# Masked cross-attention: value products in bursts of four steps, with column sums in 32-column tiles

## What was changed

`NP`, the number of PT slots, goes from 4 to 8. The value products of four steps are issued together, after every fourth step, and not one step's after each step. The column sums of a pair are four matmuls on 32-column tiles and not two on 64-column tiles. ScalarE's and VectorE's copies wait for the value product of the step `NP` earlier, as before, which is now eight steps back.

```diff
-        NP = 4
+        NP, NV = 8, 4
         PT = A("PT", [128, NP, 512])
...
                     pe.wait_ge(*sums_diag[p])
-                    for h in range(2):
-                        m = pe.matmul(bank[vb][64 * h:64 * h + 64, 256:384], ONES[:, 0:64], DG[:, h, :], start=True,
+                    for row in range(0, 128, 32):
+                        m = pe.matmul(bank[vb][row:row + 32, 256:384], ONES[:, 0:32], DG[:, row // 64, :], start=True,
                                       stop=True)
                     m.then_inc(*sums_mm.up)
...
                         project(out_steps[g - 2])
                     if g % 8 == 2:
                         bg2(1)
-                    value(g - 2)
+                    if (g - 2) % NV == NV - 1:
+                        for v in range(g - 1 - NV, g - 1):
+                            value(v)
                 if g % 8 != 2:
                     bg2(1)
```

## The program it belongs to

```python
def _L1_xattn_ref(q, k, v, mask, Wq, Wk, Wv, Wo):      # q: 4 x 128 x 512, k = v = ctx: 4 x 2048 x 512
    H, d = 16, 32
    qh = (q @ Wq.T).reshape(B, Sq, H, d).transpose(0, 2, 1, 3)
    kh = (k @ Wk.T).reshape(B, -1, H, d).transpose(0, 2, 1, 3)
    vh = (v @ Wv.T).reshape(B, -1, H, d).transpose(0, 2, 1, 3)
    scores = jnp.einsum('bhqd,bhkd->bhqk', qh, kh)
    scores = jnp.where(mask[:, None, :, :], jnp.float32(-1e9), scores) * scale
    attn = jax.nn.softmax(scores, axis=-1)
    out = jnp.einsum('bhqk,bhkd->bhqd', attn, vh)
    out = out.transpose(0, 2, 1, 3).reshape(B, Sq, Hd)
    return out @ Wo.T
```

## Baseline

| what | value |
|---|---|
| median of 3 runs | 1761.82 us |
| the profiled execution, its own time / its span | 1760.35 us / 1758.9 us |
| busy over the span: TensorE / weight loads / VectorE / ScalarE | 1684.7 / 1274.4 / 1070.8 / 908.5 us |
| mean granted TensorE clock | 0.985 of full speed; 1.00 from 688 to 1270 us |
| value products (L1321): instructions, first and last start | 2048, from 689.0 to 1269.2 us |
| one value product, median | 0.273 us |
| chain of waits that ended last | TensorE 86%, VectorE 5%, ScalarE 4% |

### Its profile

How to read it: one execution, slowest core, us unless ns; L and a number is a source line. 1 busy time by engine, 2 the same in 40 slices (tenths; PEclk the granted TensorE clock), 3 DMA queues, 4 the chain that set the end, 5 groups by cost and what they waited for, 6 DMA issues and landing times.

```text
span 1758.9 us, 29329 instructions
## 1 busy us (share of the span) xinstructions
PE 1684.7 (96%) x11102; PEld 1274.4 (72%) x11102; DVE 1070.8 (61%) x2282; ACT 908.5 (52%) x1910; POOL 126.1 (7%) x75
## 2 busy tenths in 40 slices
PE   7999999998999999999999999999999987999998
PEld 5778888886878788777777777756545555777776
DVE  5777777774643325555555555588744435787865
ACT  6666667562154224444444454477623334676763
POOL 0000000000000011000100010000011102223213
PEclk9999999998999999999999999999999997999999
DMA  6332323214620399777867786778760033888852
GB/s 234 116 108 84 96 85 96 85 60 174 239 96 0 114 287 323 228 236 216 238 190 232 220 239 185 209 197 227 256 242 7 7 132 124 285 307 288 285 194 75
DMA packets 147259, 308.53 MB, mean 175 GB/s; under 512 B 11453, under 2 KB 101565, under 8 KB 135549
## 3 DMA queue, kind: packets, MB, share of 16 engines
q1 hardware_dynamic: 145564, 301.65, 53.4%
q0 software_dynamic: 1536, 4.76, 0.9%
HBM read 225.16 MB, written 81.22 MB: 174 GB/s over the span
## 4 chain that ended last, share of the span: by engine, by line
PE 86%; DVE 5%; ACT 4%; issue 2%; DMA 1%; DVEq 1%; SPq 0%; POOL 0%; ACTq 0%; POOLq 0%
PE bank L128 16%; PE bank L130 14%; PE bank L129 14%; PE bank L1299 7%; PE bank L1321 5%; PE bank L1675 4%; PE bank L1289 3%; PE bank L2199 3%; PE bank L2203 2%; PE bank L2200 2%; PE bank L2234 2%; PE bank L1768 2%; PE bank L1332 2%; ACT T L1818 1%; DVE WS L2514 1%
## 5 line engine op out<-in xcount | busy, mean ns | idle before, releaser
L1418 DVE CUSTOM_DVE_ANT_0 TT<-bank,MASK 128x512 f32<-128x512 f32 x256 | 174.7, 683 | 22.5 <-PE bank L1289 21.8
L1365 ACT ACTIVATE TT<-TT,MX 128x512 f32<-128x512 f32 x256 | 183.5, 722 | 0.2
L2514 DVE TENSOR_TENSOR WS<-EW,WS 128x1024 fp32r<-128x1024 f32 (+1 forms) x120 | 146.9, 1234 | 59.2 <-ACT WS L2345 58.2
L2345 ACT CAST WS<-EW 128x1024 fp32r<-128x1024 f32 (+1 forms) x144 | 139.1, 977 | 50.4 <-PE bank L2203 48.7
L1299 PE MATMUL bank<-IDN,TT 128*128 128x128 f32 x1024 | 159.9, 279 | 0.0
L128 PE MATMUL bank<-BCH,WKT 128*128 128x256 f32 x512 | 154.6, 302 | 4.3 <-DVE BCL L355 4.3
L1431 DVE COPY PT<-bank 128x512 f32<-128x512 f32 x128 | 88.3, 690 | 102.1 <-PE bank L1299 99.3
L130 PE MATMUL bank<-BCH,WKT 128*128 128x256 f32 x512 | 145.3, 284 | 0.0
L129 PE MATMUL bank<-BCL,WKT 128*128 128x256 f32 x512 | 145.1, 283 | 0.0
L1299 PEld LDWEIGHTS bank<-IDN,TT 128*128 128x128 f32 x1024 | 116.0, 140 | 33.0 <-issue 22.2
L1373 ACT COPY PT<-bank 128x512 f32<-128x512 f32 x128 | 75.3, 588 | 113.1 <-PE bank L1299 113.0
(11 more groups left out here) (333 smaller groups left out, 3831.3 us busy)
## 6 DMA issues: line engine op xcount, KB each, us to landing
EW<-in_ewg SPq DMA_DIRECT2D x48, 1024.0 KB, 6.1
KST<-tmp_k SPq DMA_DIRECT2D x43, 768.0 KB, 5.7
tmp_k<-EKH SPq DMA_DIRECT2D x128, 256.0 KB, 2.8
EW<-in_ewg SPq DMA_DIRECT2D x24, 768.0 KB, 4.4
CT<-in_ctxT SPq DMA_DIRECT2D x32, 512.0 KB, 3.5
CN<-in_ctxN SPq DMA_DIRECT2D x32, 512.0 KB, 3.5
BCT<-in_ctxT SPq DMA_DIRECT2D x32, 512.0 KB, 4.4
tmp_k<-EKL SPq DMA_DIRECT2D x64, 256.0 KB, 2.8
```

What stands on the lines that cost most here:

```text
L1365: act.activation(TT[:, n % 4, cs], TT[:, n % 4, cs], ACT.Exp, bias=MX[:, n % 4, 5:6], scale=SC1, accum_out=SUM[:, b % 2, h, kc:kc + 1]).th ...
L1418: dve.tensor_tensor_reduce(TT[:, sl, 512 * kc:512 * kc + 512], bank[(0, 1, 4)[g % 3]][:], MASK[:, b % 2, 512 * kc:512 * kc + 512], 1.0, NE ...
L2345: act.copy(WS[:, i % NR, 0, 0:n * w], EW[q % NE][:, at:at + n * w]).then_inc(*w_high.up)
L2514: dve.tensor_tensor(WS[:, i % NR, 1, 0:n * w], EW[q % NE][:, at:at + n * w], f(WS[:, i % NR, 0, 0:n * w]), ALU.subtract).then_inc(*w_low.up)
```

## On the chip

Faster: a run takes 2.9% less time than it did.

The changed kernel takes 1709.79 us (median of 4 runs, 1708.34 to 1715.05) against 1761.62 us before (median of 4 runs, 1760.24 to 1762.29): ratio 0.9712, 95% interval 0.969 to 0.9735. It is 51.8 us faster. The profiled execution took 1708.63 us, its span is 1707.3 us (before 1758.9).

The account below looks back on a forecast made before the run. TensorE was taken to bound this stage. Savings of 43 to 52 us beside the background, 10 in bare steps and 5 for the sums made about 58 us, giving 1704 us, range 1680 to 1732.

Parts of the forecast that it names:

- TensorE sets the pace in this stage: Masked cross-attention: TensorE was said to be the limit, busy in 119.24 of the last 120 us, VectorE in 97.41.
- A step in a burst needs about 0.2 us and not 0.36: Value products grouped in bursts: each step should need about 0.2 us instead of 0.36, estimated from the eight instructions' starts.
- Way in 0.09 to 0.17 us, way out 0.11, and the shorter step, in sum 0.36 to 0.43 us for a passage: Entering and leaving the 32-column value products: each of 192 removed passages should save 0.36 to 0.43 us.
- 43 to 52 us beside the background: Steps accompanied by the background stream of wide matmuls: 120 removed passages should save 43 to 52 us.
- Bare steps, 10 us of at most 14: The 95 steps without background matmuls: 10 us saved, at most 14, since VectorE works 1.03 us a step.
- Sums, 5 us, part of it hidden: Column sums losing their own tile shape: 32 times some 0.15 us, 5 us saved, part hidden in the bare steps.
- The other stages stay: Outside this stage: the other stages, like the order of copies and the projections, were to stay unchanged.
- The strongest way to the other side: Bursts at 0.36 us a step starve VectorE and ScalarE; 0.05 us lost per step gives 1775 us; slower had chance 0.04.
- Transfers were said to take back a little: Transfers fill 0.7 to 0.8 of the queues in this stage and may take back a little of the gain; no size.

## Afterwards

### Why the prediction was right, and where it was off

**The main cause.** The kernel is 51.8 us faster because TensorE changes between wide tiles and 32-column tiles once in four steps and not in every step. This was shown from both sides. With small full-width matmuls of zeros put between the steps of each burst, 192 in all, the changed kernel took 1793.17 us, 83.4 us more, with the slots and the order unchanged. With the same zeros in 32-column tiles it took 1720.18 us. Bursts of two steps, that is 128 passages taken away and not 192, gave 1724.35 us. The two kinds of zeros differ by 0.38 us each, of which at most 0.16 can be the load of the wider weights. A passage is one trip from wide tiles into 32-column tiles and back; of 256 in the stage the change leaves 64.

In the profile, TensorE's weight-load queue stood still 241 times before a group of value products with nothing to wait for, 56.1 us in all; after the change it was 22 times and 5.6 us, and 23 times and 5.5 us before the column sums that head half of the bursts. The Trainium skill, "TensorEngine Tiling (Array Packing)", Tiling Modes, says that a change of tiling mode drains TensorE while a change of tile within a mode does not; the two runs with zeros agree, at 0.43 and 0.05 us each.

**TensorE sets the pace in this stage.** Right. It was busy in all of the 459.9 us during which the projections of the context run in the background, and the passages taken away there came off the time in full: the stretch took 417.8 us afterwards, 42.1 less, where 120 times 0.33 us and 3 us for the sums make 42.6.

**A step in a burst needs about 0.2 us and not 0.36.** Right, and a little low: 0.217, from 1.01 us between the first of 32 products and the matmul behind them, where one step alone takes 0.36. The eight instructions of a step last 0.273 us each, so they overlap.

**Way in 0.09 to 0.17 us, way out 0.11, and the shorter step, in sum 0.36 to 0.43 us for a passage.** The mechanism was right, the size a little high. The score is followed by a wide matmul after 0.32 us, not after 0.23 as wide matmuls follow each other, so the way into the narrow tiles costs 0.08 us of the 0.40 that lay between score and product. The way out is 0.105 us, and a step is shorter by 0.143 where 0.16 was taken. A passage comes to 0.33 us. The forecast was 43 to 52 us beside the background, with about 3 us more for the sums there; 42.1 us came, the sums included.

**Bare steps, 10 us of at most 14.** In these 95 steps without background work 11.3 us came (128.6 to 117.3 us). The full price of a passage, 72 times 0.33 us or 24 us, doesn't come through. Here TensorE is no longer alone: it is busy 113.72 of 117.3 us, VectorE 100.70 (86%). The weight-load queue waits 19.0 us for results of VectorE and ScalarE, 9.7 of them in the transposes for VectorE's copies; before the change it was 11.1 us, 9.1 of them in the value products for the same copies. That is 8 of the missing 13 us; the rest isn't traced. So it was right that VectorE takes part of the gain. The bound of 14 us was not right: it set 1.18 us, a step without a pair's extra work, against 97.41 us of VectorE's work over 95 steps, and those 97.41 us belong to a window of 120 us and include that extra work. For the whole stretch it was 128.6 us against 103.37 of VectorE's, room for 25 us. That the 10 us counted came so close to 11.3 is in part luck.

**Sums, 5 us, part of it hidden.** Right: 0.15 us for each of 32 pairs by the timeline (1.38 us from the sums to the matmul behind the burst with 64-column tiles, 1.23 with 32-column tiles), 4.8 us. With the sums left in 64-column tiles the kernel took 1713.64 us, 3.9 more, with overlapping runs. Going from 64-column to 32-column tiles costs a passage too.

**The other stages stay.** This step missed by 2.3 us in the profiled executions. The stages behind last 491.8 us and not 489.5, and in their second 100 us the mean granted clock was 0.89 and not 0.93. No run tells why the clock falls elsewhere; that it costs there is read from TensorE's busy time, 2.7 us more for the same part. It is not this pair of executions alone: these stages last 488.9 to 489.9 us in the traces of the kernel before, of the one with eight slots alone and of the one with wide zeros, and 490.8 to 493.7 in the traces of the four kernels that are faster. Why they are longer there stays open.

**The strongest way to the other side** was that a burst runs at 0.36 us a step and starves the other engines. A step in a burst took 0.217 us. In the bare steps ScalarE's copies waited 22.3 us for the transposes where it had been 35.0. VectorE did wait longer for the scores over the whole stage, 35.5 us and not 21.8, at no cost where TensorE alone set the pace. Eight slots without bursts took 1761.22 against 1762.36 us, no difference, so the deeper buffer on its own neither helps nor hurts. Transfers were said to take back a little; in the profiled execution of the changed kernel TensorE waits for none of them in this stage.

**The sum.** About 58 us were forecast and 51.6 came in the spans. The 58 were 43, 10 and 5, so the lower end of the 43 to 52 us went in, without a reason given; with the middle it would have been about 62. Beside the background 43 us and some 3 for the sums were counted, and 42.1 came: 3.9 too much, since a passage gave 0.33 us and not 0.36. The bare steps with the other 2 us for the sums gave 0.7 less than counted. The stages before gave 0.5, and the stages behind took 2.3 back.

### What to carry to other kernels

Look in the timeline for instructions in narrow tiles that stand alone between wide ones. Where the start of the next one is later than the columns explain and the idle time has no releaser, group them: here each passage taken away gave 0.33 us where TensorE was the limit, at the price of four more slots of buffer. Keep all that stands in such a group in one tile shape, small helpers like column sums too, even if that means more instructions. A matmul of another width that slips into the group costs the whole passage again: 0.43 us here for a full-width matmul that streams 32 columns.

### What the runs showed of the hardware

A 64-column tile followed by a 32-column tile is also a passage: 0.36 us from four instructions to the first product, against 0.25 from eight in the same shape.

Where the scores of 96 rows follow transposes of 128 rows, with all 128 columns in use, the weight-load queue shows no standstill before the scores or before the wide matmul behind them. That matmul starts 0.32 us after the score, where wide matmuls follow each other by 0.23.

Once TensorE is faster, transfers come into view. With the sums left in 64-column tiles, the profiled run had this in its bare steps (timeline of TensorE; the last bracket is idle time and what ended it):

```profile
1199.30 1.08 PE L1321 MATMUL bank<-PT,VG 128*32 128x128 f32 x32
...
1204.28 0.63 PE L1289 MATMUL bank<-KST,QS 96*128 96x512 f32 x1 [1.92 <-DMA KST<-tmp_k]
...
1206.12 1.93 PE L1321 MATMUL bank<-PT,VG 128*32 128x128 f32 x32
```

and these windows of the same run:

```profile
1190.00:1200.00 10.00, 9.69 (x126) 6.97 (x118) 8.98 (x30) 8.23 (x22) 0.00 (x0) 1.00 1.03 268
1200.00:1205.00 5.00, 3.08 (x33) 2.28 (x22) 3.43 (x12) 4.04 (x12) 0.00 (x0) 0.95 0.82 271
1205.00:1210.00 5.00, 5.00 (x49) 3.69 (x48) 3.27 (x9) 1.78 (x7) 0.00 (x0) 0.71 0.23 51
```

The transfers filled the queues (a DMA share of 1.03), the keys of a head came late, TensorE stood still for 1.92 us, and after that the granted clock fell to 0.71 on average over 5 us, between the two levels of 1.2 and 2.4 GHz. The next burst took 1.93 us and not 1.08. In the kernel with narrow zeros TensorE stood still for 1.23 us for the same reason, and there the granted clock stayed at 1.00. These are single executions; in those of the kernel before and of the changed kernel no such wait shows in this stage. That such events make the changed kernel's runs spread over 6.7 us (1708.34 to 1715.05) is not shown: the runs of the kernel before spread over 2.1 us beside it, but over 7.6 (1758.12 to 1765.71) beside the kernel with narrow zeros.
